# Decoder on one core: the attention maximum and its PSUM bank pair handed over in 512 columns instead of 1024

**Profile.** One profiled execution on the slowest core, in us unless ns is written; L12 is line 12 of the kernel. 1 busy time (PEld: TensorE's weight loads), 2 busy tenths in 40 slices (PEclk: granted clock), 3 DMA queues, 4 the chain that ended last, 5 costly groups with the idle time before them and its releaser, 6 DMA issues.

```text
span 1152.2 us, 24800 instructions
## 1 busy us (share of the span) xinstructions
PE 896.8 (78%) x8714; PEld 731.1 (63%) x8714; DVE 594.9 (52%) x1736; ACT 540.3 (47%) x967; POOL 198.3 (17%) x228
## 2 busy tenths in 40 slices
PE   3399999674299999799889999647999999863443
PEld 2266666333299889798889899535776667641222
DVE  4345665465431414141313225337777778767887
ACT  1423323230176667476757667523444444445542
POOL 7111100000304232222222222220101111000000
PEclk9999999886599999899989999779999999985555
DMA  5633120085113232222223222332233332000000
GB/s 146 150 92 93 53 51 1 10 275 150 55 56 94 67 99 63 82 61 84 82 64 90 73 76 85 113 87 54 76 93 93 93 92 79 8 1 0 9 10 19
DMA packets 106122, 85.82 MB, mean 74 GB/s; under 512 B 10512, under 2 KB 96272, under 8 KB 106000
## 3 DMA queue, kind: packets, MB, share of 16 engines
q1 hardware_dynamic: 101584, 74.71, 22.8%
q0 software_dynamic: 4416, 9.45, 2.8%
HBM read 53.28 MB, written 29.80 MB: 72 GB/s over the span
## 4 chain that ended last, share of the span: by engine, by line
PE 47%; DVE 20%; POOL 9%; DMA 8%; issue 8%; ACT 6%; SPq 1%; ACTq 0%; POOLq 0%; DVEq 0%
PE bank L1323 7%; PE bank L1313 7%; POOL slots_x L1137 4%; POOL scratch_b L1145 3%; PE bank L529 3%; PE bank L454 3%; DVE nmax L613 3%; PE bank L439 3%; PE bank L466 3%; PE bank L463 3%; DVE x_all L595 2%; PE bank L431 2%; DMA rest<-slots_x 2%; PE bank L435 2%; PE bank L459 2%
## 5 line engine op out<-in xcount | busy, mean ns | idle before, releaser
L1313 PE MATMUL bank<-qkp 128*128 128x128 f32 x1472 | 201.0, 280 | 8.2 <-ACT qkp L1339 3.4
L1323 PE MATMUL bank<-big,qkp 128*128 x1472 | 199.4, 279 | 6.7 <-ACT qkp L1345 5.9
L544 ACT ACTIVATE scratch_e<-bank,score_scale 128x1024 f32<-128x1024 f32 x96 | 107.0, 1115 | 205.5 <-PE bank L466 205.5
L1313 PEld LDWEIGHTS bank<-qkp 128*128 128x128 f32 x1472 | 183.4, 196 | 12.3 <-issue 6.8
L1323 PEld LDWEIGHTS bank<-big,qkp 128*128 128x128 f32 x1472 | 181.6, 194 | 9.8 <-issue 9.5
L1362 DVE COPY qkp<-bank 128x128 f32<-128x128 f32 x184 | 53.4, 290 | 239.4 <-PE bank L1304 201.2
L613 DVE TENSOR_REDUCE nmax<-bank 128x8 f32<-128x1024 f32 x96 | 117.4, 1223 | 100.1 <-PE bank L439 99.5
L1339 ACT COPY qkp<-big 128x512 f32 x184 | 113.7, 618 | 89.0 <-issue 63.7
L1345 ACT ACTIVATE qkp<-bank 128x512 f32<-128x512 f32 x184 | 109.2, 593 | 38.6 <-PE bank L1313 30.1
L463 PE MATMUL bank<-big 128*128 128x128 bf16 x768 | 106.9, 220 | 0.0
L466 PE MATMUL bank<-mt_sb,m_rows 128*128 128x128 bf16 x768 | 106.9, 220 | 0.0
(11 more groups left out here) (252 smaller groups left out, 1388.4 us busy)
## 6 DMA issues: line engine op xcount, KB each, us to landing
rest<-slots_x SPq DMA_DIRECT2D x40, 256.0 KB
big<-parts_q SPq DMA_DIRECT2D x72, 128.0 KB
big<-parts_k SPq DMA_DIRECT2D x72, 128.0 KB
slots_y<-scratch_b SPq DMA_DIRECT2D x20, 256.0 KB
slots_y<-chunks SPq DMA_DIRECT2D x20, 256.0 KB
parts_q<-qkp SPq DMA_DIRECT2D x12, 384.0 KB, 2.5
parts_k<-qkp SPq DMA_DIRECT2D x12, 384.0 KB, 2.6
big<-in_L_ffn_W SPq DMA_DIRECT2D x1, 4096.0 KB, 21.5
```

The source lines that it names most:

```text
L544: act.activation(probs[g % 2][:, 1024 * half:1024 * half + 1024], bank[1][:, :], ACT.Exp, scale=score_scale[:, s:s + 1]).then_inc(exp_done, 1)
L1313: mm = pe.matmul(pb(2 + j % 2)[:, P * c:P * c + P], w1_block[j % 2][:, P * c:P * c + P], xsT_sb[j % 2], start=True, stop=True, skip_group_ ...
L1323: mm = pe.matmul(pb(6 + j % 2)[:, 0:D], hT_sb[j % 2][:, P * c:P * c + P], w2_sb[:, bass.ds(e + P * c, D)], start=(c == 0), stop=(c == FC - 1))
```

**Timings so far.**

- median of three runs: 1155.71 us (1153.63 to 1157.63)
- profiled execution: time, span: 1153.98 us, 1152.2 us
- TensorE matmul busy: 896.8 us, 78% of the span
- VectorE busy: 594.9 us, 52%
- ScalarE busy: 540.3 us, 47%
- 47 to 190 us (in the first attention): TensorE, VectorE busy: 137.07, 82.97 of 143.00 us
- 800 to 1013 us (second and third attention): TensorE, VectorE busy: 197.57, 162.10 of 213.00 us
- granted TensorE clock in both stretches: 1.00
- chain that ended last: TensorE, VectorE: 47%, 20% of the span
- of that chain, the maximum (L613): 3%

**Reference program.**

```python
x = _layernorm(x + _L0_attn_ref(x, ...))      # 16 heads of 8, position bias
x = _layernorm(x + _L0_xattn_ref(x, ctx, ...))
x = _layernorm(x + _L0_ffn_ref(x, ...))       # 16 experts, 4 rounds
x = _layernorm(x + _L1_attn_ref(x, ...))      # 16 heads of 8, causal
x = _layernorm(x + _L1_xattn_ref(...))        # 16 heads of 8, mask
x = _layernorm(x + _L1_ffn_ref(x, ...))

# each of the three 16-head attentions
att = softmax(q @ k.T * scale + bias)         # exp(s - max) / sum
out = att @ v
```

**Modification.** The maximum of a half becomes two reductions of 512 columns, four heads each. The semaphores `s_ready` and `s_free` count banks instead of pairs: TensorE signals after the last matmul of each bank, and waits ahead of each bank for the reduction of the same bank in the half before. The number of matmuls and their order are unchanged; the waits on the final counts are adapted.

```diff
             def scores(g, half):
 
                 s, p, j = g // NSEQ, g // CB % 2, g % CB
-                if g + half:
-                    pe.wait_ge(s_free, 2 * g + half)
                 for b in range(2):
                     dst = bank[0][:, 512 * b:512 * b + 512]
+                    if g + half:
+                        pe.wait_ge(s_free, 4 * g + 2 * half + b - 1)
                     if s == 0:
...
                         mm = pe.matmul(dst[:, P * k:P * k + P], stack[:, p, 0, h, P * j:P * j + P],
                                        stack[:, p, 1, h, P * j:P * j + P], start=False, stop=(k == 3),
                                        skip_group_check=True)
-                mm.then_inc(s_ready, 1)
+                    mm.then_inc(s_ready, 1)
...
             def maximum(g, half):
-                dve.wait_ge(s_ready, 2 * g + half + 1)
-                dve.tensor_reduce(nmax[:, 8 * half:8 * half + 8], heads(bank[0][:, :]), AX.X, ALU.max,
-                                  negate=True).then_inc(s_free, 1)
+                for b in range(2):
+                    m0 = 8 * half + 4 * b
+                    dve.wait_ge(s_ready, 4 * g + 2 * half + b + 1)
+                    dve.tensor_reduce(nmax[:, m0:m0 + 4], heads(bank[0][:, 512 * b:512 * b + 512]), AX.X, ALU.max,
+                                      negate=True).then_inc(s_free, 1)
...
-                    dve.wait_ge(s_free, 2 * t + 2)
+                    dve.wait_ge(s_free, 4 * t + 4)
...
-                    pe.wait_ge(s_free, 2 * 3 * NSEQ)
+                    pe.wait_ge(s_free, 4 * 3 * NSEQ)
```

**Forecast.** TensorE, nearly always busy in the attention stages, was taken as the bound, with only waits under 3% of the span able to shrink. Gains of 3.6 and 1.8 us less some 2 us gave net 3.4: 1152.3 us, range 1146 to 1159.

**Effect.** The kernel needs nearly the same time, 0.39% less.

The changed kernel takes 1150.64 us (median of 20 runs, 1146.15 to 1158.19) against 1155.38 us for the kernel before, timed beside it: a ratio of 0.9961, 95% interval [0.9945, 0.9977]. That is 4.7 us, or 0.4%, faster.

The account below looks back on a forecast made before the run.

Parts of the forecast that it names:

- The waits that should shrink: TensorE's 18 waits at L435 for a maximum, second and third attention: about 0.2 us saved in each, 3.6 us.
- The wait ahead of the turn of the maxima: At L518, 12 waits from 800 to 1015 us, 9.0 us in all: 0.3 us saved in half of them, 1.8 us.
- a late VectorE that becomes later: Where VectorE is late, its reductions run 0.16 us longer and part of the gain returns ahead of L518; some 2 us lost.
- The price of the split: Two reductions of 0.69 us for one of 1.22: 0.16 us more VectorE time per half, some 15 us over 96, mostly idle.
- The way to a slower kernel: Late VectorE delays nmax about 0.3 us in some 20 steps, nothing gained elsewhere: about 1162 us; chance of slower 0.17.

**Why the prediction was right, and where its terms were not.**

The prediction of a small gain, 1152.3 us, was right: the kernel went from 1155.38 to 1150.64 us, by 4.7 us where 3.4 were forecast. A step is the work of one group of 128 tokens in one attention; there are 48, numbered from 0, and a step's length is the time between two turns of the maxima (L518). The main cause of the gain is that TensorE refills the first bank of a pair while VectorE is still reading the second, in the few steps in which VectorE arrives late: of the 5.1 us that the profiled attentions lost, 2.9 us lie in six of the 48 steps (12, 18, 19, 20, 43 and 45), and 2.1 us in the first steps of the first and the second attention. With TensorE refilling each bank early but VectorE reading only when both are full, the kernel took 1152.27 us against 1154.59, and those six steps fell from 53.11 to 50.37 us together (50.19 with the whole change). With VectorE reading each bank early but TensorE refilling only when both were read, they stayed at 52.91 us and the kernel at 1153.68 us.

That the sum came so near is in part luck. The forecast was 3.6 us at the waits for a maximum, plus 1.8 us ahead of the turn of the maxima, less 2 us for cutting the maximum in two. The traces show 2.2 us at the waits that it counted and 0.7 us at one that it did not, a loss ahead of the turn of the maxima, a smaller price, and 2.1 us in two steps that it did not treat apart.

**How it works, in step 43.** VectorE comes late, since it has cleared a buffer for 1.82 us (L1710). Before, the refill waits for the whole maximum (start us, us, instruction):

```profile
977.93 1.82 DVE L1710 MEMSET scratch_b<- 128x2112 f32 x1 [0.39 <-issue]
...
979.91 1.22 DVE L613 TENSOR_REDUCE nmax<-bank 128x8 f32<-128x1024 f32 x1
982.27 1.23 DVE L613 TENSOR_REDUCE nmax<-bank 128x8 f32<-128x1024 f32 x1 [1.15 <-PE bank L439]
...
976.61 0.22 PE L518 MATMUL bank<-ident_b,nparts 128*128 128x128 bf16 x1
...
981.19 0.39 PE L435 MATMUL bank<-scratch_b,ident_b 128*128 128x512 bf16 x1 [0.93 <-DVE nmax L613]
...
984.31 0.22 PE L518 MATMUL bank<-ident_b,nparts 128*128 128x128 bf16 x1
```

After the change it starts 0.74 us, not 1.28 us, after the first reduction began, and VectorE runs its four reductions nearly without a pause (start us, us, instruction):

```profile
979.76 2.69 DVE L615 TENSOR_REDUCE nmax<-bank 128x4 f32<-128x512 f32 x4
...
976.46 0.22 PE L518 MATMUL bank<-ident_b,nparts 128*128 128x128 bf16 x1
...
980.50 0.39 PE L435 MATMUL bank<-scratch_b,ident_b 128*128 128x512 bf16 x1 [0.39 <-DVE nmax L615]
...
983.79 0.22 PE L518 MATMUL bank<-ident_b,nparts 128*128 128x128 bf16 x1
```

From the previous turn of the maxima to this one the step takes 7.33 us instead of 7.71.

**The waits that should shrink.** The prediction gave 0.2 us to each of 18 waits of TensorE for a maximum, all at L435 in the second and third attention, 3.6 us. Five of them (steps 18, 19, 20, 43 and 45) gave 2.2 us, 0.4 to 0.5 us each, and step 16, with which the second attention begins, 0.3 us; the other twelve gave nothing. The largest single gain, 0.74 us in step 12, came at a wait in the first attention (L431) that the prediction left out (us, times, before the change; none is left after it):

```profile
  PEld bank L431: 2.8, 3
```

**The wait ahead of the turn of the maxima.** The prediction took 0.3 us from half of 12 waits there, 1.8 us. This term failed: from 800 to 1015 us these waits grew from 9.0 to 13.9 us while those ahead of the scores fell from 12.6 to 7.2. The twelve waits lie in the same twelve steps in which the waits for a maximum gave nothing, and they grew for two reasons.

In six of them (21, 25, 29, 33, 37 and 41; 2.8 us of the 4.9), in which the q, k and v of a later chunk of four groups are built, GpSimd sets when the maxima are packed. L518 waits for the packing, and for an addition that VectorE runs right behind it. Step 29, before (start us, us, instruction):

```profile
869.77 1.22 DVE L613 TENSOR_REDUCE nmax<-bank 128x8 f32<-128x1024 f32 x1 [0.38 <-PE bank L439]
...
871.36 1.19 DVE L631 TENSOR_TENSOR nparts<-nmax,nparts 128x16 bf16<-128x16 f32 x1
...
871.25 1.27 POOL L415 TENSOR_TENSOR x_all<-x_all,row_bias 128x512 f32<-128x512 f32 x1
...
872.90 0.22 PE L518 MATMUL bank<-ident_b,nparts 128*128 128x128 bf16 x1 [1.13 <-DVE x_all L639]
```

And after:

```profile
869.41 1.28 DVE L615 TENSOR_REDUCE nmax<-bank 128x4 f32<-128x512 f32 x2
870.73 0.71 DVE L632 CAST nparts<-nmax 128x16 bf16<-128x16 f32 x1
871.47 1.19 DVE L633 TENSOR_TENSOR nparts<-nmax,nparts 128x16 bf16<-128x16 f32 x1
...
871.37 1.27 POOL L415 TENSOR_TENSOR x_all<-x_all,row_bias 128x512 f32<-128x512 f32 x1
...
873.01 0.22 PE L518 MATMUL bank<-ident_b,nparts 128*128 128x128 bf16 x1 [1.51 <-DVE x_all L641]
```

An instruction on 16 columns, 0.17 us elsewhere, lasts 1.19 us and ends within 0.03 us of GpSimd's addition beside it, before and after. The maxima were done at 870.69 us after the change, relative to the addition's end 0.42 us earlier than before (870.99), and the step still took 9.57 us. When GpSimd was held back until the packing was done, the packing took 0.17 us, and steps 33, 37 and 41 took 8.01 to 8.10 us with the change and 8.47 or 8.48 us without it: a gain is there, but GpSimd hides it. The Trainium skill, "SBUF — State Buffer", section "Who interferes with whom", says that an operation of VectorE with two inputs in SBUF contends with a GpSimd operation that reads SBUF, over a pair of ports that it calls an exclusive lock. The trace agrees: 1.19 us instead of 0.17 beside an addition of 1.27 us.

In the other six (24, 28, 32, 36, 40 and 44; 2.1 us of the 4.9), a layer norm is worked out and no GpSimd operation runs beside the packing. Five of them show VectorE at work from the first maximum to the packing without a pause, with nine small instructions and the second maximum in between, so scores that come earlier are not read earlier. Step 32, first maximum and packing, before:

```profile
890.29 1.23 DVE L613 TENSOR_REDUCE nmax<-bank 128x8 f32<-128x1024 f32 x1
...
894.45 0.17 DVE L630 CAST nparts<-nmax 128x16 bf16<-128x16 f32 x1
```

And after:

```profile
890.40 1.29 DVE L615 TENSOR_REDUCE nmax<-bank 128x4 f32<-128x512 f32 x2
...
894.68 0.17 DVE L632 CAST nparts<-nmax 128x16 bf16<-128x16 f32 x1
```

The packing comes 4.28 us after the first maximum began, not 4.16: twice the price of a split. This is what the prediction called a late VectorE that becomes later, and said would return as a wait ahead of L518.

**The price of the split.** The prediction charged 0.16 us more VectorE time per half, from a record of 0.69 us for 512 columns, and some 2 us where VectorE is late. This term was mis-sized. Two reductions in a row start 0.60 us apart, and from the start of the pair to the next instruction it is 1.19 us, against 1.13 us for one reduction of 1024 columns: 0.06 us. With two reductions whose banks are handed over together both ways, the six steps were 0.30 us longer in all, and the 48 steps 0.9 us, if the first one and two with a late transfer are left out. That kernel took 1156.81 us against 1154.59, ratio 1.0013 [0.9997, 1.003], so the times alone do not exclude a price of 2 us; the traces speak for about half of it. The Trainium skill, "Perfetto Trace Analysis", section "Optimizing Scalar/DVE Operations", says that the recorded duration holds a write part which overlaps the next instruction; the trace agrees in kind, with 0.68 us recorded and 0.60 us between starts.

**What was not counted.** The first step of the first attention, in which the pipeline is empty and every hand-over is on the path, took 5.59 us instead of 7.36, and step 16 (the first of the second attention) 5.83 instead of 6.12. With the early reading alone they took 6.20 and 5.19 us, so the early reading has a share here, but its size is uncertain, since TensorE's pace in these two steps differs between traces. In step 0, kernels with the same code up to there showed 7.36 and 8.61 us, with matmuls of 512 columns in the second half at 0.38 us in the one and 0.63 us in the other. In step 16, which follows 18 us in which TensorE waited for a transfer, the granted clock stood at 0.50 (1.2 GHz) for the first 3.5 us before the change and for the first 5.5 us after it, and then rose to 1.00.

**The way to a slower kernel** that the prediction named, a late VectorE made later by two reductions, was seen in the six layer norm steps above, but small: they are 0.1 us longer together (47.43 us instead of 47.33), and the largest loss in one is 0.19 us, in step 24. All steps beside the two first and the six that gained add up to a gain of 0.1 us.

**What to carry to other kernels.**

Where a producer and a consumer pass a pair of banks, handing them over singly helps in the steps in which the consumer is late, since the refill then hides behind its second half; look for those steps one by one, not for an average wait. Before such a gain is counted, follow the saved time to the next wait on the same engine and ask what ends that one: here it was a third engine in six steps and the consumer's other work in six more. The price of cutting an instruction is read from the distance between the starts of two in a row, not from the recorded duration of one.

**What the hardware showed that was not expected.**

A packing instruction of VectorE on 16 columns went from 0.17 to 1.19 us beside GpSimd's addition of 512 columns, and back to 0.17 us when that addition was moved behind it. Recorded durations of VectorE instructions in a row overlap: 0.68 us for a reduction of 512 columns, 0.60 us from one start to the next. After an idle 25 us TensorE's first score matmuls took 0.63 us for 512 columns, later ones 0.38 us, while the granted clock was recorded as 1.00 (2.4 GHz) in the whole stretch (40 to 52 us of the trace before); the same pace of 0.63 us in step 16 stands beside a recorded 0.50 (1.2 GHz). When the pace changed in the first step differed between traces and moved that step by up to 1.3 us between kernels with the same code up to there.
